# A language-model tower on one core: moving the gate product to slot 2, spreading B and C, and putting the low part ahead of the sums

## The chip, the core and the metric

The kernel runs on one core of one Trainium2 chip. The metric is the device time of one execution in microseconds (us). Before the change it is 608.01 us, the median of 3 runs (607.03 to 609.33).

The core has a matrix engine (PE), a vector engine (DVE), a scalar engine for functions of one value (ACT), a general engine (POOL) and a queue that only issues transfers (SP). Each works through its own list of instructions in program order, and they wait for each other by counters (semaphores).

## The reference

Two sequences of 1024 tokens (features D = 64) go through an embedding with a gate, four "mamba" blocks (two forward in time, two backward), and a mixture of small matrices. Nearly all time is in the mamba blocks:

```python
xi, z = split(x @ inproj.T, 2)
xi    = silu(causal_conv(xi) + convb)
dbc   = xi @ xproj.T                      # rank-4 part, Bm (16), Cm (16)
delta = softplus(dbc[:4] @ dtw.T + dtb)
h_t   = exp(delta * A) * h_(t-1) + (delta * xi) * Bm    # for 128 channels x 16 states
y     = sum_over_states(h * Cm) + Dp * xi
x     = x + (y * silu(z)) @ outw.T
```

`z` is the gate. It is used only once, when the states of a block have been summed.

## The kernel before

**Units and steps.** The work of the blocks is cut into 8 units: 4 blocks (index `i`) times the 2 sequences (index `b`); a unit is `(i, b)`. A unit has 16 steps (`STEPS`). A step `t` handles 8 channels times 16 states on the 128 partitions, 1024 positions in a row:

- SP loads the step sizes, spread over the partitions, from `dl_hbm` into `dta` (L564), three steps ahead.
- ACT makes the decay of it: `exp(scale * dta)` (L1018).
- PE spreads the inputs into a bank pair `u` with a selection matrix (L1781; two matmuls).
- DVE multiplies `u` by `brep`, the spread B (L1364), and runs the scan along time (L1382). In 3 of 16 steps ("fed" steps 3, 7, 11; in the first unit only 11) POOL does that product (L687) from a transfer, and DVE only scans (L1378).
- POOL multiplies the states by `crep`, the spread C (L682).
- PE adds the states up into `y`, in 4 batches of 4 steps and 2 halves (`sum_states`, L1754). It waits for POOL's last product of the batch (`hc_done`).
- At the end DVE multiplies `y` by `sz`, the gate after its silu (L1371).

**Slots.** `run_slots` writes the order out by hand. In slot `s` of a unit every engine issues its step part (PE: `u` of step `s+1`; ACT: the decay of step `s+1`; POOL: the product of step `s-1`; DVE: step `s`), and then `prepare(unit, s)`: a piece of the preparation of the *next* unit. So the preparation of the next unit shares the in-order lists with the steps of this one. In the first unit, slots -1 to 8 stand ahead of the loop and the preparation of unit (0, 1) is placed by the table `PREP_AT`: slot 5 takes piece 0, slot 6 piece 1, slot 7 pieces 3, 4, 5, slot 8 pieces 6, 7, 8.

**Preparation on PE and ACT.** PE has two banks for it, `low_bank` and `p_bank` (each 128 x 512); a product can't start until ACT has read what the bank held. `prep_mm` counts the products made, `prep_read` those read, and `prep_no` turns a kind of product (K_XI, K_DT, ...) into its number in that order. The argument `back` of `product` says how many numbers back the last reading of the same bank lies. Before the change, of each unit: slot 15 and 0 the convolution (L1551), slot 2 two products into `low_bank` that nobody reads (L1718), slot 3 the step sizes (K_DP), slots 6 and 7 the two halves of B, both through `low_bank`, slot 8 the two halves of the gate (K_Z, `low_bank` and `p_bank`), slots 10 and 11 the halves of C, both through `p_bank`, slots 13 and 14 the low part (K_LO: the input minus its rounded high part, L1740 and L1745; its first half waits for the cast of the high part on ACT, L984). ACT reads them: B in slots 7 and 8 and C in slots 11 and 12 (L976), the gate in slot 9 (L980) into `sz[b]`. In slot 1 of the unit's own steps ACT loads the table of silu, makes `xi` of the next unit (L952), then the silu of the gate in place in `sz` (L790), and loads the other table (L955).

**Step sizes.** ACT takes abs and relu from the banks (L963, L965), then exp and ln (L969, L971); POOL adds (`dl`, L507) and in slot 10 multiplies by `xi` (`uu`, L511). SP waits for L507 before it stores `dl` (L589) and goes on with the next load.

Other names: L1807 and L1813 are the output product of the previous unit into `p_bank`, L1677 is the line of all simple products (`product`), L1578 the first steps' `u`, L1797 the skip term, L484 the norm on POOL, `hi` and `lo` two 128 x 1024 tensors used for the first unit's high and low part (and again behind the last unit).

Of the kernel before, what the change touches and what calls it, by code (L numbers as in the profile page):

```python
# [77 lines left out]
    5: (0,), 6: (1,), 7: (3, 4, 5), 8: (6, 7, 8)}  # L78
# [6 lines left out]
K_XI, K_DT, K_DP, K_OUT, K_B, K_Z, K_MS, K_C, K_LO = range(9)  # L85
# [49 lines left out]
def first_no(i, b):  # L135

    return PER_BLOCK * i + (2 if b else -13)


def prep_no(unit, kind, k=0):
# [11 lines left out]
    if kind == K_OUT:  # L154

        return first_no(i + 1, b) + 5 - b
    at = {K_XI: k, K_DT: 2, K_DP: 3 - b + k, K_B: 6 - b + k, K_Z: 8 - b + k, K_C: (10 - b, 12 - b)[k],
          K_LO: 13 - b + k}[kind]
    if fixed and i == 0 and kind in (K_XI, K_DP):
        at += 1  # L160
# [60 lines left out]
def tower_kernel(nc, ids, table, wpack, outw, res, consts, spack, mpack, rows, lattice, out):  # L221
    with ExitStack() as ctx:
# [123 lines left out]
        c_gw = spare_lo  # L346
        gate_stack = [t[:, 0:T] for t in stack]
# [372 lines left out]
        def _(act):  # L720
# [67 lines left out]
            def silu_of_gate(unit):  # L788
                act.wait_ge(prep_read, prep_no(unit, K_Z, 1))
                nc.scalar.activation(sz[unit[1]], sz[unit[1]], ACT.Silu).then_inc(z_ready, 1)  # L790
# [151 lines left out]
            def prepare(unit, s):  # L942
# [13 lines left out]
                if s == 2 and b == 0:  # L956
                    act.wait_ge(prep_mm, prep_no(unit, K_DT))
                    nc.scalar.copy(w_dt[:, :], p_bank[:, 0:DI]).then_inc(prep_read, 1)
                if s == 4:
# [12 lines left out]
                for kind, dst, half, src, at in ((K_B, brep[b], 0, low_bank, 7), (K_B, brep[b], 1, low_bank, 8),  # L972
                                                 (K_C, crep[b], 0, p_bank, 11), (K_C, crep[b], 1, p_bank, 12)):
# [3 lines left out]
                if s == 9:  # L977
                    for half, src in enumerate((low_bank, p_bank)):
                        act.wait_ge(prep_mm, prep_no(unit, K_Z, half))
                        nc.scalar.copy(sz[b][:, half * H:(half + 1) * H], src[:, :]).then_inc(prep_read, 1)  # L980
# [530 lines left out]
        def _(pe):  # L1511
# [191 lines left out]
            def prepare(unit, s):  # L1703
# [4 lines left out]
                if s == 2 and b == 0:  # L1708
                    product(prep_no(unit, K_DT), p_bank[:, 0:DI], wraw[0:RANK, X4:X4 + DI],
                            wraw[0:RANK, DTW:DTW + DI])  # L1710
                if s == 3:
# [3 lines left out]
                if s == 2:  # L1715
                    pe.wait_ge(prep_read, prep_no(unit, K_XI, 1))
                    for _ in range(2):
                        nc.tensor.matmul(low_bank[:, :], ident, xi[b][:, 0:H], start=True, stop=True)  # L1718
                if s in (6, 7):
                    half = s - 6  # L1720
                    if b == 0:
                        pe.wait_ge(wx_in, 16 * i + 16)
                    product(prep_no(unit, K_B, half), low_bank[:, :], wraw[:, XB:XB + P], xi[b][:, half * H:(half + 1) * H],
# [336 lines left out]
```

## Time and profile before

| | |
|---|---|
| median of 3 runs | 608.01 us (607.03 to 609.33) |
| profiled execution, its own time | 606.94 us |
| its span, first to last instruction | 605.1 us |
| busy: DVE, POOL, PE, ACT | 530.9, 484.8, 456.6, 348.9 us |
| granted clock of PE, mean | 0.906 of full speed |

The page's table of slices says that from about 100 us to 500 us DVE is busy for 90% or more of every slice but a few, and POOL for about as much. The stretches are: 0 to 58 us the front (embedding, first convolution, first preparation), 58 to about 510 us the 8 units, then the mixture. A busy share of 98% is the most DVE shows when it never waits, since between two of its instructions lie about 0.1 us.

### The profile page before, as it was taken

The numbers are of one execution on the slowest core, as the hardware profiler recorded it, in microseconds if no ns is written. First come the engines' busy times: TensorE is split into PE (matmuls) and PEld (weight loads), VectorE is DVE, ScalarE is ACT, GpSimd is POOL, SyncE is SP. The second block draws the span as 40 slices with busy tenths as digits, with TensorE's granted clock in tenths as the row PEclk, the third lists the DMA queues.
The fourth block names the chain that finished last, engine by engine and source line by source line (L and its number), as shares of the span: only waits on it lengthen the run. The fifth ranks groups of instructions, "written<-read, shape, count | busy, mean of one in ns | idle before, by whom it ended". The sixth has DMA issues, their size and how long they took to land.

```text
span 605.1 us, 6563 instructions
## 1 busy us (share of the span) xinstructions
PE 456.6 (75%) x1880; PEld 169.7 (28%) x1880; DVE 530.9 (88%) x517; ACT 348.9 (58%) x492; POOL 484.8 (80%) x231
## 2 busy tenths in 40 slices
PE   4578877776497769767776985787579645999995
PEld 2246322231122213222221322122134212233432
DVE  5646896999979999999999999999999999689684
ACT  1348896786748568766856675686875432222121
POOL 5432678889978999899799989979989958476882
PEclk9988996899979879987997999799899956899998
DMA  7611986788957897797779788768978979038001
GB/s 112 36 62 46 232 200 172 190 195 192 240 141 194 218 227 182 188 239 182 182 195 252 182 198 218 190 170 196 232 181 209 233 183 242 9 89 209 0 2 35
DMA packets 32453, 100.60 MB, mean 166 GB/s; under 512 B 6192, under 2 KB 8240, under 8 KB 32304
## 3 DMA queue, kind: packets, MB, share of 16 engines
q1 hardware_dynamic: 31920, 99.82, 65.7%
q0 software_dynamic: 512, 0.53, 2.5%
q8 instruction: 10, 0.16, 0.1%
q14 instruction: 11, 0.09, 0.1%
HBM read 92.99 MB, written 6.29 MB: 164 GB/s over the span
## 4 chain that ended last, share of the span: by engine, by line
DVE 31%; PE 23%; issue 22%; ACT 8%; DMA 8%; POOL 6%; DVEq 1%; SPq 1%; POOLq 0%; ACTq 0%
DVE u L1364 13%; PE u L1956 8%; DVE arena L1382 8%; DMA arena<-dl_hbm 6%; DVE arena L1378 5%; POOL arena L682 5%; PE y L1754 3%; PE low_bank L1740 2%; PE u L1781 1%; POOL arena L654 1%; ACT arena L1018 1%; DVE arena L1371 1%; DMA blk<-in_mpack 1%; DMA arena<-in_table,idx_u 1%; PE u L1578 1%
## 5 line engine op out<-in xcount | busy, mean ns | idle before, releaser
L682 POOL TENSOR_TENSOR arena<-arena 128x1024 f32<-128x1024 f32 x128 | 301.4, 2366 | 42.5 <-DVE arena L1382 31.2
L1382 DVE TENSOR_TENSOR_SCAN arena<-arena,u 128x1024 f32<-128x1024 f32 x105 | 240.1, 2287 | 12.9 <-ACT arena L1018 1.6
L1018 ACT ACTIVATE arena<-arena,a_cur 128x1024 f32<-128x1024 f32 x103 | 117.2, 1145 | 42.4 <-DMA arena<-dl_hbm 41.1
L1781 PE MATMUL u<-stack,sel 128*128 128x512 f32 x202 | 81.6, 488 | 79.5 <-DVE arena L1382 64.8
L1364 DVE TENSOR_TENSOR u<-u,arena 128x1024 f32<-128x1024 f32 x105 | 127.1, 1210 | 13.7 <-PE u L1781 11.3
L1754 PE MATMUL y<-arena,cst 128*32 128x512 f32 x512 | 79.3, 720 | 16.6 <-POOL arena L682 16.6
L1781 PEld LDWEIGHTS u<-stack,sel 128*128 128x128 f32 x202 | 33.1, 202 | 149.5 <-DVE arena L1382 100.5
L1956 PE MATMUL u<-arena 128*64 128x512 f32 x256 | 59.1, 605 | 1.0 <-DVE arena L1504 1.0
L687 POOL TENSOR_TENSOR arena<-arena 128x1024 f32<-128x1024 f32 x23 | 54.4, 2367 | 0.0
L1378 DVE TENSOR_TENSOR_SCAN arena<-u,arena 128x1024 f32<-128x1024 f32 x23 | 52.2, 2270 | 0.0
L1018 ACT ACTIVATE u<-arena,a_cur 128x1024 f32<-128x1024 f32 x23 | 25.7, 1119 | 38.2 <-DVE arena L1382 36.2
L716 POOL TENSOR_TENSOR arena<-arena 128x1024 f32<-128x1024 f32 x12 | 28.3, 2366 | 14.3 <-PE u L1956 14.3
L716 POOL TENSOR_TENSOR arena<-arena,hn 128x1024 f32<-128x1024 f32 x12 | 28.3, 2369 | 8.5 <-PE u L1956 6.8
L1504 DVE TENSOR_TENSOR arena<-arena,y 128x1024 f32<-128x1024 f32 x20 | 23.7, 1217 | 10.6 <-PE u L1956 7.1
L1551 PE MATMUL p_bank<-arena 64*128 64x512 f32 x56 | 27.7, 614 | 4.9 <-ACT stack L990 3.6
L1551 PE MATMUL low_bank<-arena 64*128 64x512 f32 x56 | 27.7, 614 | 0.0
L1956 PEld LDWEIGHTS u<-arena 128*64 128x64 f32 x256 | 17.3, 138 | 36.8 <-issue 32.9
L1754 PEld LDWEIGHTS y<-arena,cst 128*32 128x32 f32 x512 | 12.8, 118 | 52.7 <-issue 27.7
L1504 DVE TENSOR_TENSOR arena<-arena,u 128x1024 f32<-128x1024 f32 x20 | 23.4, 1213 | 0.4 <-PE u L1956 0.4
L654 POOL DMA_INDIRECT arena<-in_table,idx_u x16 | 15.7, 984 | 8.1 <-issue 4.3
L1677 PE MATMUL p_bank<-arena,wraw 128*128 128x512 f32 x28 | 17.7, 718 | 5.4 <-ACT arena L976 5.4
L990 ACT CAST stack<-low_bank 64x512 fp32r<-64x512 f32 x14 | 8.1, 580 | 20.4 <-PE low_bank L1745 20.3
(391 smaller groups left out, 738.2 us busy)
## 6 DMA issues: line engine op xcount, KB each, us to landing
arena<-dl_hbm SPq DMA_DIRECT2D x126, 512.0 KB, 4.7
arena<-uu_hbm SPq DMA_DIRECT2D x23, 512.0 KB, 6.2
arena<-x_hbm SPq DMA_DIRECT2D x16, 512.0 KB, 11.7
dl_hbm<-arena SPq DMA_DIRECT2D x8, 512.0 KB, 5.4
wraw<-in_wpack SPq DMA_DIRECT2D x4, 385.5 KB
uu_hbm<-arena SPq DMA_DIRECT2D x16, 64.0 KB, 3.8
arena<-in_lattice SPq DMA_DIRECT2D x1, 1024.0 KB, 10.1
arena<-in_spack SPq DMA_DIRECT2D x1, 768.0 KB, 4.2
```

The costliest lines, as they stand in the source:

```text
L682: nc.gpsimd.tensor_tensor(hst[t % H_RING], hst[t % H_RING], crep[unit[1]], ALU.mult).then_inc(hc_done, 1)
L687: nc.gpsimd.tensor_tensor(hst[(s + 2) % H_RING], hst[(s + 2) % H_RING], brep[cur[1]], ALU.mult) \
L716: nc.gpsimd.tensor_tensor(zring[m % ZRING], x, scores, ALU.mult).then_inc(z_pool, 1)
L1018: nc.scalar.activation(decay, dta[t % A_RING], ACT.Exp, scale=a_cur[:, g:g + 1]).then_inc(dta_ready, 1)
L1364: nc.vector.tensor_tensor(u_pair[s % 2][:, :], u_pair[s % 2][:, :], brep[b], ALU.mult) \
L1378: nc.vector.tensor_tensor_scan(hst[s % H_RING], u_pair[s % 2][:, :], hst[s % H_RING], 0.0, ALU.mult, ALU.add).then_inc(scan_done, 1)
L1382: nc.vector.tensor_tensor_scan(hst[s % H_RING], dta[s % A_RING], u_pair[s % 2][:, :], 0.0, ALU.mult, ALU.add).then_inc(scan_done, 1)
L1504: nc.vector.tensor_tensor(zring[m % ZRING], x, scores[:, :], ALU.mult).then_inc(z_dve, 1)
L1551: last.append(nc.tensor.matmul(banks[half][:, cols], w_xi[r_, at:at + DI], xn_pk[r_, tap + cols.start:tap + cols.stop], start=(tap == 0), ...
L1754: last = nc.tensor.matmul(y_bank[half][32 * q:32 * q + 32, :], cst[:, SUM + m * 32:SUM + (m + 1) * 32], hst[t % H_RING][:, half * H:(half ...
L1781: last = nc.tensor.matmul(u_pair[t % 2][:, half * H:(half + 1) * H], sel[:, SEL + g * P:SEL + (g + 1) * P], stack[b][:, o:o + H], start=Tr ...
L1956: last = nc.tensor.matmul(lat_bank[b][half * D:(half + 1) * D, :], lat[:, n * D:(n + 1) * D], zring[m % ZRING][:, half * H:(half + 1) * H] ...
```

## The change

Four things are moved, one is taken out:

- The gate product (K_Z) is made in slot 2 rather than in slot 8; ACT reads it in slot 2 too, rather than in slot 9, and into `hi` (called `z_raw`) rather than `sz[b]`. The silu in slot 1 of the unit's own steps reads `hi` and writes `sz`.
- The second product of B goes to slot 8 and into `p_bank`, the first to slot 7; ACT reads them in slots 8 and 9.
- The second product of C goes from slot 11 to 12, its reading on ACT from slot 12 to 13.
- In slot 13 PE makes the first half of the low part ahead of the sum of batch 2, not behind it.
- The two unread products of slot 2 (L1718) are gone.
- Ahead of the loop, `PREP_AT` gives slot 6 pieces 1 and 2, slot 7 pieces 3 and 4, slot 8 pieces 5 to 8.

```diff
 SECOND_AT, PREP_AT = {0: (0,), 1: (1,), 2: (2,), 3: (3,), 4: (4,), 5: (5,)}, {
-    5: (0,), 6: (1,), 7: (3, 4, 5), 8: (6, 7, 8)}
+    5: (0,), 6: (1, 2), 7: (3, 4), 8: (5, 6, 7, 8)}
...
-    at = {K_XI: k, K_DT: 2, K_DP: 3 - b + k, K_B: 6 - b + k, K_Z: 8 - b + k, K_C: (10 - b, 12 - b)[k],
+    at = {K_XI: k, K_DT: 2, K_Z: 3 - b + k, K_DP: 5 - b + k, K_B: 8 - b + k, K_C: (10 - b, 12 - b)[k],
           K_LO: 13 - b + k}[kind]
...
+        z_raw = hi[:, :].bitcast(F32)
...
                 act.wait_ge(prep_read, prep_no(unit, K_Z, 1))
-                nc.scalar.activation(sz[unit[1]], sz[unit[1]], ACT.Silu).then_inc(z_ready, 1)
+                raw = sz[0] if isinstance(unit[0], int) and unit == (0, 0) else z_raw
+                nc.scalar.activation(sz[unit[1]], raw, ACT.Silu).then_inc(z_ready, 1)
...
+                if s == 2:
+                    if isinstance(i, int) and unit == (0, 1):
+                        act.wait_ge(stack_moved, 64)
+                    act.wait_ge(z_ready, w)
+                    for half, src in enumerate((low_bank, p_bank)):
+                        act.wait_ge(prep_mm, prep_no(unit, K_Z, half))
+                        nc.scalar.copy(z_raw[:, half * H:(half + 1) * H], src[:, :]).then_inc(prep_read, 1)
...
-                for kind, dst, half, src, at in ((K_B, brep[b], 0, low_bank, 7), (K_B, brep[b], 1, low_bank, 8),
-                                                 (K_C, crep[b], 0, p_bank, 11), (K_C, crep[b], 1, p_bank, 12)):
+                for kind, dst, half, src, at in ((K_B, brep[b], 0, low_bank, 8), (K_B, brep[b], 1, p_bank, 9),
+                                                 (K_C, crep[b], 0, p_bank, 11), (K_C, crep[b], 1, p_bank, 13)):
...
-                if s == 9:
-                    for half, src in enumerate((low_bank, p_bank)):
-                        act.wait_ge(prep_mm, prep_no(unit, K_Z, half))
-                        nc.scalar.copy(sz[b][:, half * H:(half + 1) * H], src[:, :]).then_inc(prep_read, 1)
...
+                if s == 2:
+                    if b == 0:
+                        pe.wait_ge(wz_scaled, 2 * i + 2)
+                    for half, dst in enumerate((low_bank, p_bank)):
+                        gate_product(unit, half, dst, 1 if b and not half else 2)
...
-                if s == 2:
-                    pe.wait_ge(prep_read, prep_no(unit, K_XI, 1))
-                    for _ in range(2):
-                        nc.tensor.matmul(low_bank[:, :], ident, xi[b][:, 0:H], start=True, stop=True)
-                if s in (6, 7):
-                    half = s - 6
+                if s in (7, 8):
+                    half = s - 7
...
-                if s == 8:
-                    if b == 0:
-                        pe.wait_ge(wz_scaled, 2 * i + 2)
-                    for half, dst in enumerate((low_bank, p_bank)):
-                        gate_product(unit, half, dst, 1 + half)
-                if s in (10, 11):
-                    half = s - 10
+                if s in (10, 12):
+                    half = s // 2 - 5
...
                     last.then_inc(prep_mm, 1)
+                    if s == 13:
+                        sum_states((i, 0) if b else (i - 1, 1), 2, 0)
...
-                if s >= 5 and s % 4 in (1, 2) and cur is not None:
+                if s >= 5 and s % 4 in (1, 2) and cur is not None and not (s == 13 and nxt is not None):
                     sum_states(cur, s // 4 - 1, s % 4 - 1)
```

Three places show the new order. Lines of the changed kernel are some 5 higher (L1784 is the old L1781, L1757 the old L1754, L1682 the old L1677, L1023 the old L1018). The first place is PE in slots 11 to 14 of a unit, first before:

```order
L1781 MATMUL u<-stack,sel 128x512 x2
L1676 REGISTER_ALU
L1677 MATMUL p_bank<-arena,wraw 128x512
L1777 REGISTER_ALU
L1781 MATMUL u<-stack,sel 128x512 x2
L1777 REGISTER_ALU
L1781 MATMUL u<-stack,sel 128x512 x2
L1754 MATMUL y<-arena,cst 32x512 x4
L1737 ISA
L1738 REGISTER_ALU
L1740 MATMUL low_bank<-arena,cst 64x512 x2
L1745 MATMUL low_bank<-stack,minus 128x512 x2
```

and with the change:

```order
L1784 MATMUL u<-stack,sel 128x512 x2
L1681 REGISTER_ALU
L1682 MATMUL p_bank<-arena,wraw 128x512
L1780 REGISTER_ALU
L1784 MATMUL u<-stack,sel 128x512 x2
L1738 ISA
L1739 REGISTER_ALU
L1741 MATMUL low_bank<-arena,cst 64x512 x2
L1746 MATMUL low_bank<-stack,minus 128x512 x2
L1757 MATMUL y<-arena,cst 32x512 x4
L1780 REGISTER_ALU
L1784 MATMUL u<-stack,sel 128x512 x2
```

The product of C is one `u` later, and the sum of batch 2 now stands between the low part and the `u` of step 15. The second place is ACT in slots 6 to 8 ahead of the loop (`a_cur` marks the decays, `bias` abs and relu), first before:

```order
L955 ACT_TABLE_LOAD
L1018 ACTIVATE arena<-arena,a_cur 128x1024
L963 ACTIVATE arena<-p_bank,bias 128x512
L965 ACTIVATE arena<-p_bank,bias 128x512
L963 ACTIVATE arena<-low_bank,bias 128x512
L965 ACTIVATE arena<-low_bank,bias 128x512
L969 ACTIVATE arena<-arena 128x1024
L971 ACTIVATE arena<-arena,cst 128x1024
L1018 ACTIVATE arena<-arena,a_cur 128x1024
L976 COPY arena<-low_bank 128x512 x2
```

and with the change:

```order
L957 ACT_TABLE_LOAD
L967 COPY hi<-low_bank 128x512
L967 COPY hi<-p_bank 128x512
L1023 ACTIVATE arena<-arena,a_cur 128x1024
L972 ACTIVATE arena<-p_bank,bias 128x512
L974 ACTIVATE arena<-p_bank,bias 128x512
L972 ACTIVATE arena<-low_bank,bias 128x512
L974 ACTIVATE arena<-low_bank,bias 128x512
L1023 ACTIVATE arena<-arena,a_cur 128x1024
L978 ACTIVATE arena<-arena 128x1024
L980 ACTIVATE arena<-arena,cst 128x1024
L985 COPY arena<-low_bank 128x512
```

The two copies of the gate stand ahead of the decay of step 8, and the decay of step 9 stands ahead of exp and ln. The third place is PE at the end of the part ahead of the loop (the last `u` but one, B and the gate), first before:

```order
L1781 MATMUL u<-stack,sel 128x512 x2
L1677 MATMUL low_bank<-arena,wraw 128x512 x2
L1677 MATMUL low_bank<-arena,w_z 128x512
L1677 MATMUL p_bank<-arena,w_z 128x512
L216 UNCONDITIONAL_BRANCH
L216 ISA
L1781 MATMUL u<-stack,sel 128x512 x2
```

and with the change:

```order
L1784 MATMUL u<-stack,sel 128x512 x2
L1682 MATMUL low_bank<-arena,wraw 128x512
L1682 MATMUL p_bank<-arena,wraw 128x512
L216 UNCONDITIONAL_BRANCH
L216 ISA
L1784 MATMUL u<-stack,sel 128x512 x2
```

Of four products ahead of the `u` of step 10, three of which went through `low_bank`, two are left, each with its own bank.

## Rows read from the trace of the kernel before

**Rows 1.** The page's first part: busy time, share of the span, instructions.

```profile
PE 456.6 (75%) x1880; PEld 169.7 (28%) x1880; DVE 530.9 (88%) x517; ACT 348.9 (58%) x492; POOL 484.8 (80%) x231
```

**Rows 2.** DVE's waits: who for whom, us in total, times, longest us.

```profile
DVE u L1364 <- PE u L1781: 11.3, 9, 4.2
```

**Rows 3.** Timeline of DVE: start us, length us, engine, line, operands [idle before <-releaser].

```profile
73.56 1.23 DVE L1364 TENSOR_TENSOR u<-u,arena 128x1024 f32<-128x1024 f32 x1 [0.41 <-PE u L1781]
...
89.04 2.29 DVE L1382 TENSOR_TENSOR_SCAN arena<-arena,u 128x1024 f32<-128x1024 f32 x1
...
94.02 2.29 DVE L1382 TENSOR_TENSOR_SCAN arena<-arena,u 128x1024 f32<-128x1024 f32 x1 [1.57 <-ACT arena L1018]
...
100.52 1.23 DVE L1364 TENSOR_TENSOR u<-u,arena 128x1024 f32<-128x1024 f32 x1 [4.21 <-PE u L1781]
...
104.06 2.26 DVE L1378 TENSOR_TENSOR_SCAN arena<-u,arena 128x1024 f32<-128x1024 f32 x1
...
172.01 1.23 DVE L1364 TENSOR_TENSOR u<-u,arena 128x1024 f32<-128x1024 f32 x1 [1.79 <-PE u L1781]
...
176.54 1.23 DVE L1364 TENSOR_TENSOR u<-u,arena 128x1024 f32<-128x1024 f32 x1 [0.91 <-PE u L1781]
...
227.23 1.23 DVE L1364 TENSOR_TENSOR u<-u,arena 128x1024 f32<-128x1024 f32 x1 [0.74 <-PE u L1781]
...
281.59 1.23 DVE L1364 TENSOR_TENSOR u<-u,arena 128x1024 f32<-128x1024 f32 x1 [0.90 <-PE u L1781]
...
390.60 1.23 DVE L1364 TENSOR_TENSOR u<-u,arena 128x1024 f32<-128x1024 f32 x1 [1.07 <-PE u L1781]
...
437.39 1.23 DVE L1364 TENSOR_TENSOR u<-u,arena 128x1024 f32<-128x1024 f32 x1 [0.27 <-PE u L1781]
```

**Rows 4.** Timeline of PE, slots 13 and 14 of unit (1, 1).

```profile
273.72 1.22 PE L1781 MATMUL u<-stack,sel 128*128 128x512 f32 x2 [2.73 <-DVE arena L1382]
276.29 1.93 PE L1754 MATMUL y<-arena,cst 128*32 128x512 f32 x8 [1.35 <-POOL arena L682]
278.16 1.98 PE L1740 MATMUL low_bank<-arena,cst 128*64 128x512 f32 x4
...
280.82 0.74 PE L1781 MATMUL u<-stack,sel 128*128 128x512 f32 x2
```

**Rows 5.** Timeline of ACT there: the cast of the high part.

```profile
272.03 1.04 ACT L984 CAST stack<-arena 64x1024 fp32r<-64x1024 f32 x1
```

**Rows 6.** Timeline of PE, slots 13 and 14 of unit (0, 1).

```profile
165.83 1.94 PE L1754 MATMUL y<-arena,cst 128*32 128x512 f32 x8 [1.85 <-POOL arena L682]
...
170.75 1.22 PE L1781 MATMUL u<-stack,sel 128*128 128x512 f32 x2
```

**Rows 7.** Timeline of PE, end of the part ahead of the loop.

```profile
94.51 2.08 PE L1677 MATMUL low_bank<-arena,wraw 128*128 128x512 f32 x2 [2.51 <-ACT arena L976]
...
99.27 1.22 PE L1781 MATMUL u<-stack,sel 128*128 128x512 f32 x2
```

**Rows 8.** Timeline of ACT there.

```profile
87.37 1.15 ACT L1018 ACTIVATE arena<-arena,a_cur 128x1024 f32<-128x1024 f32 x1
...
91.80 1.15 ACT L971 ACTIVATE arena<-arena,cst 128x1024 f32<-128x1024 f32 x1
92.86 1.13 ACT L1018 ACTIVATE arena<-arena,a_cur 128x1024 f32<-128x1024 f32 x1
```

**Rows 9.** Timeline of POOL there.

```profile
93.03 2.35 POOL L507 TENSOR_TENSOR arena<-arena 128x1024 f32<-128x1024 f32 x1 [2.80 <-ACT arena L971]
...
97.63 2.36 POOL L687 TENSOR_TENSOR arena<-arena 128x1024 f32<-128x1024 f32 x1
```

**Rows 10.** Timeline of ACT in unit (2, 0): the decay of step 4.

```profile
294.66 1.13 ACT L1018 ACTIVATE arena<-arena,a_cur 128x1024 f32<-128x1024 f32 x1
```

**Rows 11.** Timeline of DVE there: the scan of step 4.

```profile
300.30 2.29 DVE L1382 TENSOR_TENSOR_SCAN arena<-arena,u 128x1024 f32<-128x1024 f32 x1
```

**Rows 12.** PE by stretch around the unread products: busy, granted clock, DMA.

```profile
290.60:294.50 3.90, 3.88 (x21) 1.00 0.61 165
```

More of the change, by code:

```diff
@@ L82 @@
 Q = H // 2
-K_XI, K_DT, K_DP, K_OUT, K_B, K_Z, K_MS, K_C, K_LO = range(9)
+K_XI, K_DT, K_Z, K_DP, K_OUT, K_B, K_MS, K_C, K_LO = range(9)
 YZ = 0
@@ L154, in prep_no @@
     if kind == K_OUT:
-        return first_no(i + 1, b) + 5 - b
-    at = {K_XI: k, K_DT: 2, K_DP: 3 - b + k, K_B: 6 - b + k, K_Z: 8 - b + k, K_C: (10 - b, 12 - b)[k],
+        return first_no(i + 1, b) + 7 - b
+    at = {K_XI: k, K_DT: 2, K_Z: 3 - b + k, K_DP: 5 - b + k, K_B: 8 - b + k, K_C: (10 - b, 12 - b)[k],
           K_LO: 13 - b + k}[kind]
-    if fixed and i == 0 and kind in (K_XI, K_DP):
+    if fixed and i == 0 and kind in (K_XI, K_Z, K_DP):
         at += 1
@@ L1714, in prepare @@
                                 xi[b][:, half * H:(half + 1) * H], back=1 if half == 0 else 2)
-                if s == 2:
-                    pe.wait_ge(prep_read, prep_no(unit, K_XI, 1))
-                    for _ in range(2):
-                        nc.tensor.matmul(low_bank[:, :], ident, xi[b][:, 0:H], start=True, stop=True)
-                if s in (6, 7):
-                    half = s - 6
+                if s in (7, 8):
+                    half = s - 7
                     if b == 0:
                         pe.wait_ge(wx_in, 16 * i + 16)
-                    product(prep_no(unit, K_B, half), low_bank[:, :], wraw[:, XB:XB + P], xi[b][:, half * H:(half + 1) * H],
-                            1 if half or isinstance(i, int) and i == 0 else 2)
-                if s == 8:
-                    if b == 0:
-                        pe.wait_ge(wz_scaled, 2 * i + 2)
-                    for half, dst in enumerate((low_bank, p_bank)):
-                        gate_product(unit, half, dst, 1 + half)
-                if s in (10, 11):
-                    half = s - 10
+                    product(prep_no(unit, K_B, half), (low_bank, p_bank)[half][:, :], wraw[:, XB:XB + P],
+                            xi[b][:, half * H:(half + 1) * H], 1 if half == 0 and isinstance(i, int) and i == 0 else 2)
+                if s in (10, 12):
+                    half = s // 2 - 5
                     product(prep_no(unit, K_C, half), p_bank[:, :], wraw[:, XC:XC + P], xi[b][:, half * H:(half + 1) * H],
```

## The prediction

> **What bounds the kernel now.** I read the busy shares first: DVE is busy for 88% of the span and POOL for 80% [rows 1]. The 8 units are DVE's. So what counts is where DVE still waits, and the list of its waits has one that matters: 9 waits of together 11.3 us for the spread inputs `u` of PE [rows 2]. DVE's timeline places them [rows 3]: 4.21 us at step 10 of unit (0, 0), 1.79 and 0.91 us at step 15 of unit (0, 1) and at the step behind it, 0.27 us at step 13 of (3, 0), 0.41 us at step 4 of (0, 0), which the change doesn't touch, and four of 0.74 to 1.07 us at step 15 of the units (1, 0), (1, 1), (2, 0) and (2, 1) (the first, the second and the last stand there). One more, 1.57 us at step 9 of unit (0, 0), is for a decay of ACT. Together 12.5 us lie in reach; a forecast is a count of how many of these end, and of what is late next.
>
> **Step 15: the low part ahead of the sum.** PE waits 1.35 us for POOL's product of step 11 and starts the sum at 276.29. Behind it stand the low part at 278.16 and `u` of step 15 at 280.82 [rows 4]; DVE gets it at 281.59, 0.90 us late [rows 3]. The low part waits for nothing of that product. It needs the cast of the high part, which ends at 272.03 + 1.04 = 273.07 [rows 5], and comes behind `u` of step 14, which ends at 273.72 + 1.22 = 274.94. It takes 280.82 - 278.16 = 2.66 us, so ahead of the sum it ends at 277.6. The sum then takes 1.9 us, to 279.5, and `u` 0.74 us, to 280.2. DVE wants it at 281.59 - 0.90 = 280.69. The wait ends, with 0.5 us to spare, and next in line is POOL itself: its release would put `u` at 276.25 + 1.9 + 0.7 = 278.9. So the four waits go: 11.3 less the other five is 3.71 us. What is queued behind the low part, should its cast be late, is the sum and `u` of step 15; the cast has 1.9 us of cover. Bounds: 0 (the new sum ends as late as the old) and -3.71.
>
> In unit (0, 1) all of this runs slowly: from the sum at 165.83 to `u` at 170.75 are 4.92 us, of which the low part takes 4.92 - 1.87 = 3.05 [rows 6]. The 1.85 us of waiting ahead of the sum put the end of `u` of step 14 at 163.98. Low part to 167.0, sum to 168.9, `u` to 170.1, and DVE wants it at 172.01 - 1.79 = 170.2: the 1.79 us go. The next `u` reaches DVE at 176.54, 5.8 us behind the start of this one; now it is 168.9 + 5.8 = 174.7, and that is the gain to keep: 176.54 - 174.7 = 1.9 us, out of 2.70. I take -1.9, between 0 and -2.7. At step 13 of unit (3, 0) the second product of C stood ahead of `u` and waited for ACT to read its bank; it now stands behind it: -0.27, or nothing.
>
> **Ahead of the loop.** B, B and the gate go through `low_bank` one after the other: the second B at 94.51 has waited 2.51 us for ACT, and `u` of step 10 starts only at 99.27 [rows 7]. Now each half of B has its own bank. I walk through the new order with the durations of the rows. ACT is done with its table at 87.37, and then makes the decay of step 8 [rows 8]. Now the gate's two copies come first, about 0.5 us each, so this decay ends at 89.5 rather than at 88.4, and DVE's scan of step 8, at 89.04 before [rows 3], is 0.5 us later. The step sizes on PE wait for the copies too; abs and relu, which lie between 88.4 and 90.7 ahead of exp and ln, now fill 89.5 to 91.8. The decay of step 9 comes next and ends at 92.9, not at 94.0: scan 9 starts at 93.0 instead of 94.02. Both halves of B are made by 93.9 and `u` of step 10 by 94.7; DVE wants it at 95.3, and its decay ends at 96.9. Step 10 is some 5 us early.
>
> But exp and ln stand behind all that: ln ends at 95.1 rather than at 91.80 + 1.15 = 92.95. POOL's addition L507 waits for it (2.80 us, to 93.03), and its list goes on without a gap over one product to the fed product of step 11, which ends at 97.63 + 2.36 = 99.99 [rows 9]. That moves to 102.1. DVE, done with step 10 at 99.2, waits there for 2.9 us, a new wait, and starts scan 11 at 102.1 instead of 104.06 [rows 3]. Of 5.8 us of waits (4.21 + 1.57) 1.9 are won. POOL is then 2.1 us behind its old place up to step 11's product, which now ends near 111.4; low part ahead, the sum and `u` of step 15 follow by 114.0 and DVE wants them at 115, so the 1.9 hold. SP's load for step 12 stands behind a store that waits for L507, so it is issued at 97.5 at best, not at 95.4; DVE scans step 12 at 105.6, which leaves 8 us for load and decay: nothing. Bounds of this term: 0 (POOL's lag costs 2 us more) and -5.8 (it is hidden).
>
> **The rest of a unit.** The gate's copies in slot 2 put 1.1 us ahead of the decay that ACT starts at 294.66 [rows 10]; it would end at 296.9, and DVE's scan needs it at 300.30 [rows 11]. Slot 9 gives the 1.1 us back. Nothing; without that cover 1.1 us a unit. The second half of C has a `u` ahead of it and is first used in the next unit: nothing. SP's loads and the fed products keep their places.
>
> **The unread products.** In the stretch that holds them and little else PE is busy for 3.88 of 3.90 us, and the granted clock is 1.00 [rows 12], the higher level (2.4 GHz). They take 2 us, the gate's pair in their place 1.1. Taking them out frees PE where DVE waits for nothing: 0. The Trainium skill ("TensorE: Matmul & The Clock Gate", "What's actually happening") says that the default state is throttled and activity releases it: with less work in slot 2 the matmuls of slots 3 to 6 could fall to the lower level. The row agrees that a busy PE has the high clock; what it does without these products no row here shows. By that rule the sum would be that of the third rival.
>
> **The sum.** -3.7 - 1.9 - 0.3 - 1.9 = -7.8 us. On the profiled execution, 606.94 us, that is 599.1; the median of the runs is 1.07 us above it, and 608.01 - 7.8 = 600.2. I predict 600.2.
>
> **The rivals.**
> - POOL's lag ahead of the loop is hidden and all waits go: 608.0 - 12.5 = 595.5. For it: with `u` ready DVE could go on. Against it: ln, L507 and the fed product are one chain [rows 8, 9]. Chance 0.12, up to 597.5.
> - The waits change hands. The lag eats the gain ahead of the loop and in unit (0, 1) too; what is left is 3.7 + 0.3: 604. For it: POOL, busy for 80%, already decides when the sum of step 11 starts [rows 4]. Against it: 1.8 us lie between that and the need (278.9 against 280.69). Chance 0.2, from 602.8 to 605.5.
> - Slower, by the clock. Without the unread products the granted clock falls to its lower level (1.2 GHz) in slots 3 to 6, where `u`, skip, sums and output product fill PE. A `u` took 1.22 us in one place and 0.74 in another [rows 4]; if a stretch of 4 us becomes one of 8 and slack takes half of the rest, DVE loses 2 us a unit, 14 in 7: 608 + 14 - 8 = 614. It decides from 1.2 us a unit on. Chance 0.04.
> - It does nothing that can be measured: `u` of step 15 is as late behind the sum as it was behind the low part, and POOL's lag takes the rest: 607. Against it: the 1.35 us in which PE has nothing to do [rows 4]. Chance 0.05.
>
> **How the numbers follow.** The forecast, 597.5 to 602.8, has 0.59. The range that leaves out 2 in 10 is 596 to 604.5: most of the second rival, part of the first. Within 0.5% (605 to 611; about what a measurement of this kernel can tell from no change) are the fourth rival and the upper edge of the second, 0.08. Slower 0.04, faster 0.88.
>
> **What would show it.** In the new profile DVE no longer waits for `u` at step 15 of units (1, 0) to (2, 1); it waits some 3 us for POOL at scan 11, from 99 to 102; ln on ACT ends near 95; the low part lies ahead of the sum, and the sum starts within 1.5 us of POOL's release. The prediction is wrong if step 15 still waits, if scan 11 starts at 99 or at 104, or if the clock in slots 3 to 6 is below 1.00.

## The result and the profile after

The changed kernel runs in 600.10 us (median of 4, 599.83 to 600.48), against 607.52 us of the kernel before in the same comparison (4 runs, 606.84 to 609.33): 0.9881 of it, 95% interval 0.9862 to 0.9900. The median falls by 7.4 us. The profiled execution took 600.22 us (before 606.94), 6.7 us less. The prediction was 600.2 us.

The busy time of every engine is within 2 us of what it was [rows 1], but for PE's weight loads (169.7 us before); the page's first part now reads:

```profile
PE 458.5 (77%) x1856; PEld 174.9 (29%) x1856; DVE 530.8 (89%) x517; ACT 350.4 (59%) x492; POOL 484.1 (81%) x231
```

So DVE does the same work with fewer gaps. Its waits (who for whom, us in total, times, longest us), against 11.3 us for `u` before [rows 2]:

```profile
DVE arena L1383 <- POOL arena L688: 3.4, 1, 3.4
...
DVE u L1369 <- PE u L1784: 1.3, 4, 0.4
...
DVE arena L1387 <- ACT arena L1023: 1.1, 3, 0.7
```

11.3 us in 9 waits have become 1.3 us in 4, and a new wait of 3.4 us for POOL has come. For ACT's decays DVE waits 1.1 us in 3, before 1.6 us in 1. DVE's timeline places them (columns as in [rows 3]; 58.41 is the first multiplication of the units, at 57.91 before):

```profile
58.41 1.23 DVE L1369 TENSOR_TENSOR u<-u,arena 128x1024 f32<-128x1024 f32 x1 [1.42 <-PE u L1583]
...
97.11 2.29 DVE L1387 TENSOR_TENSOR_SCAN arena<-arena,u 128x1024 f32<-128x1024 f32 x1 [0.24 <-ACT arena L1023]
102.83 2.29 DVE L1383 TENSOR_TENSOR_SCAN arena<-u,arena 128x1024 f32<-128x1024 f32 x1 [3.43 <-POOL arena L688]
...
116.10 1.23 DVE L1369 TENSOR_TENSOR u<-u,arena 128x1024 f32<-128x1024 f32 x1 [0.44 <-PE u L1784]
...
276.83 1.23 DVE L1369 TENSOR_TENSOR u<-u,arena 128x1024 f32<-128x1024 f32 x1 [0.35 <-PE u L1784]
...
437.49 1.23 DVE L1369 TENSOR_TENSOR u<-u,arena 128x1024 f32<-128x1024 f32 x1 [0.30 <-PE u L1784]
```

Unit (0, 1) and three of the four others have no wait at step 15 any more. Scan 10 starts at 97.11, with no wait for `u` ahead of it (that was 4.21 us), and scan 11 waits 3.43 us for POOL. The wait at 116.10, step 15 ahead of the loop, and the one at 437.49, step 15 of unit (3, 0), are new; small ones remain.

The chain that now holds scan 11 is read from ACT and POOL. First ACT: ln, then the decays of steps 12 and 13, and the cast of the high part:

```profile
94.41 1.15 ACT L980 ACTIVATE arena<-arena,cst 128x1024 f32<-128x1024 f32 x1
...
103.33 1.15 ACT L1023 ACTIVATE arena<-arena,a_cur 128x1024 f32<-128x1024 f32 x1 [4.23 <-DMA arena<-dl_hbm]
...
107.71 1.15 ACT L1023 ACTIVATE arena<-arena,a_cur 128x1024 f32<-128x1024 f32 x1 [1.51 <-DMA arena<-dl_hbm]
108.76 1.03 ACT L989 CAST stack<-arena 64x1024 fp32r<-64x1024 f32 x1
```

Then POOL there:

```profile
95.64 2.37 POOL L508 TENSOR_TENSOR arena<-arena 128x1024 f32<-128x1024 f32 x1 [5.15 <-ACT arena L980]
...
100.29 2.33 POOL L688 TENSOR_TENSOR arena<-arena 128x1024 f32<-128x1024 f32 x1
```

ln ends at 95.56; the addition L508 has waited 5.15 us for it, and the fed product that scan 11 reads ends at 102.62. SP's queue waits for the same addition, to store what it makes, and the loads for steps 12 and 13 stand behind:

```profile
98.04 0.34 SPq L590 DMA_DIRECT2D dl_hbm<-arena  x1
98.60 0.52 SPq L565 DMA_DIRECT2D arena<-dl_hbm  x1
...
102.62 1.23 SPq L565 DMA_DIRECT2D arena<-dl_hbm  x2
```

That is what ACT waits for at 103.33 and 107.71, and the cast stands behind these decays: it ends at 109.79. PE shows the rest:

```profile
93.87 1.03 PE L1784 MATMUL u<-stack,sel 128*128 128x512 f32 x2
...
108.69 1.22 PE L1784 MATMUL u<-stack,sel 128*128 128x512 f32 x2 [0.59 <-DVE arena L1387]
109.92 1.98 PE L1741 MATMUL low_bank<-arena,cst 128*64 128x512 f32 x4
...
112.98 1.94 PE L1757 MATMUL y<-arena,cst 128*32 128x512 f32 x8
114.84 1.22 PE L1784 MATMUL u<-stack,sel 128*128 128x512 f32 x2
```

`u` of step 10, which began at 99.27 [rows 7], begins at 93.87. The low part begins right behind `u` of step 14, which had waited for DVE's scan of step 12; the cast is done 0.1 us earlier. All of it runs at the lower level of the clock (a `u` of 1.22 us, a sum of 1.94): `u` of step 15 is there at 116.06, and DVE was ready at 115.66.

Slots 13 and 14 of unit (1, 1), to be laid beside [rows 4]:

```profile
269.50 1.22 PE L1784 MATMUL u<-stack,sel 128*128 128x512 f32 x2 [1.47 <-DVE arena L1387]
270.65 1.98 PE L1741 MATMUL low_bank<-arena,cst 128*64 128x512 f32 x4
...
273.70 1.94 PE L1757 MATMUL y<-arena,cst 128*32 128x512 f32 x8
275.57 1.22 PE L1784 MATMUL u<-stack,sel 128*128 128x512 f32 x2
```

PE's gap of 1.35 us for POOL is filled by the low part. And unit (0, 1), to be laid beside [rows 6]:

```profile
163.93 1.98 PE L1741 MATMUL low_bank<-arena,cst 128*64 128x512 f32 x4
...
166.99 1.54 PE L1757 MATMUL y<-arena,cst 128*32 128x512 f32 x8
168.46 0.73 PE L1784 MATMUL u<-stack,sel 128*128 128x512 f32 x2
```

Here the granted clock rises in the middle of the sum, and `u` ends at 169.2; before it ended at 172.0.

**Where the 6.7 us of the profiled executions come from.** I cut both traces at DVE's first multiplication of the units, and at its multiplication of `y` (L1371 before, L1376 after) at the end of unit (0, 0), of unit (3, 0) and of the last unit. To the first cut it takes 57.91 us before and 58.41 after (+0.5); from there to the end of unit (0, 0) 72.93 and 71.97 (-0.96); over the next six units 327.83 and 321.31 (-6.52); over the last unit 58.87 both times; behind it 87.56 and 87.84 (+0.28). That adds up to the difference of the spans, 605.1 - 598.4. In the six units the waits for `u` fall from 6.68 to 0.65 us, which is 6.03 of the 6.52; the rest is gaps too short for the profile to name. These are two single executions, and the stretches themselves move from one execution of a kernel to the next: in the two later profiles of the changed kernel (e5 and e11 below) the first of them takes 71.98 and 74.08 us, the six units 321.61 and 320.80, the last unit 60.88 and 58.87. In e11 DVE waits 2.19, 0.34 and 0.56 us between 75 and 87 us, where the profile above has one wait of 0.18. So the gain of the six units repeats within a microsecond, and the 0.96 us ahead of the loop need not.

### The profile page after: what moved, and what is told of

It is laid out like the page before. It is cut to its first block, busy times and chain, and to the rows that moved or that the text cites. A ratio compares the mean times of both kernels' runs of the same rounds, so it can differ in the third digit from the quotient of the medians.

```text
span 598.4 us, 6519 instructions
## 1 busy us (share of the span) xinstructions
PE 458.5 (77%) x1856; PEld 174.9 (29%) x1856; DVE 530.8 (89%) x517; ACT 350.4 (59%) x492; POOL 484.1 (81%) x231
## 4 chain that ended last, share of the span: by engine, by line
DVE 26%; issue 24%; POOL 20%; PE 19%; DMA 6%; ACT 3%; SPq 1%; DVEq 1%; POOLq 0%; ACTq 0%
POOL arena L683 14%; DVE u L1369 9%; PE u L1959 8%; DVE arena L1387 8%; DVE arena L1383 3%; DMA arena<-dl_hbm 3%; POOL arena L688 2%; POOL arena L508 2%; PE y L1757 1%; POOL arena L655 1%; DMA arena<-in_table,idx_u 1%; PE u L1784 1%; DMA blk<-in_mpack 1%; PE u L1583 1%; PE low_bank L1741 1%
## 5 line engine op out<-in xcount | busy, mean ns | idle before, releaser
L683 POOL TENSOR_TENSOR arena<-arena 128x1024 f32<-128x1024 f32 x128 | 300.9, 2364 | 33.1 <-DVE arena L1387 22.4
L1784 PE MATMUL u<-stack,sel 128*128 128x512 f32 x202 | 90.5, 534 | 84.1 <-DVE arena L1387 61.2
L1023 ACT ACTIVATE arena<-arena,a_cur 128x1024 f32<-128x1024 f32 x103 | 117.5, 1148 | 52.0 <-DMA arena<-dl_hbm 50.6
L1784 PEld LDWEIGHTS u<-stack,sel 128*128 128x128 f32 x202 | 36.6, 221 | 167.5 <-DVE arena L1387 108.8
L1757 PE MATMUL y<-arena,cst 128*32 128x512 f32 x512 | 73.6, 673 | 8.5 <-POOL arena L683 8.5
L688 POOL TENSOR_TENSOR arena<-arena 128x1024 f32<-128x1024 f32 x23 | 54.3, 2360 | 0.0
L1023 ACT ACTIVATE u<-arena,a_cur 128x1024 f32<-128x1024 f32 x23 | 25.7, 1118 | 35.3 <-DVE arena L1387 30.0
L717 POOL TENSOR_TENSOR arena<-arena 128x1024 f32<-128x1024 f32 x12 | 28.3, 2364 | 14.3 <-PE u L1959 14.3
L1682 PE MATMUL p_bank<-arena,wraw 128*128 128x512 f32 x42 | 28.2, 761 | 0.9 <-ACT arena L985 0.9
L1757 PEld LDWEIGHTS y<-arena,cst 128*32 128x32 f32 x512 | 12.5, 116 | 43.7 <-issue 29.3
L508 POOL TENSOR_TENSOR arena<-arena 128x1024 f32<-128x1024 f32 x7 | 16.5, 2359 | 5.1 <-ACT arena L980 5.1
## 6 DMA issues: line engine op xcount, KB each, us to landing
arena<-x_hbm SPq DMA_DIRECT2D x16, 512.0 KB, 11.3
```

The costliest lines, as they stand in the source:

```text
L683: nc.gpsimd.tensor_tensor(hst[t % H_RING], hst[t % H_RING], crep[unit[1]], ALU.mult).then_inc(hc_done, 1)
L688: nc.gpsimd.tensor_tensor(hst[(s + 2) % H_RING], hst[(s + 2) % H_RING], brep[cur[1]], ALU.mult) \
L717: nc.gpsimd.tensor_tensor(zring[m % ZRING], x, scores, ALU.mult).then_inc(z_pool, 1)
L1023: nc.scalar.activation(decay, dta[t % A_RING], ACT.Exp, scale=a_cur[:, g:g + 1]).then_inc(dta_ready, 1)
L1757: last = nc.tensor.matmul(y_bank[half][32 * q:32 * q + 32, :], cst[:, SUM + m * 32:SUM + (m + 1) * 32], hst[t % H_RING][:, half * H:(half ...
L1784: last = nc.tensor.matmul(u_pair[t % 2][:, half * H:(half + 1) * H], sel[:, SEL + g * P:SEL + (g + 1) * P], stack[b][:, o:o + H], start=Tr ...
```

## The experiments

Each comparison is with the kernel before on the same chip. e1 to e8 ran on one chip, e9 to e12 on another. A ratio is an estimate over all runs of both kernels and need not be the quotient of the two medians (for e1 that quotient is 0.9922).

**e1: the low part alone.** The kernel before, with two edits of the change:

```diff
                     last.then_inc(prep_mm, 1)
+                    if s == 13:
+                        sum_states((i, 0) if b else (i - 1, 1), 2, 0)
...
-                if s >= 5 and s % 4 in (1, 2) and cur is not None:
+                if s >= 5 and s % 4 in (1, 2) and cur is not None and not (s == 13 and nxt is not None):
```

> The kernel before, with only the low part put ahead of the sum of batch 2 in slot 13. Theory (each wait of DVE has its own cause, and the low part behind the sum causes those at step 15): the waits at step 15 of units (0,1) to (2,1) and the one behind the first go, 1.79 + 0.91 + 0.74 + 0.90 + 1.00 + 1.07 = 6.4 us, of which the changed kernel kept 0.35: ratio to before 0.990, 6 us less. The waits of 1.57 and 4.21 us ahead of the loop stay. Rival (it needs the second half of C out of slot 11, or the unread products away, to have room on PE): less than 3 us, ratio above 0.995.

Measured: 601.72 us, ratio 0.9893 (0.9849 to 0.9936). Ahead of the loop the waits of 1.56 and 4.22 us stand as before (72.64 us from the first cut to the second), the six units take 322.28 us. That is 5.55 of the 6.52 us, so most of the loop's gain is this edit's. What is left of the waits in one unit shows its limit:

```profile
376.54 1.22 PE L1783 MATMUL u<-stack,sel 128*128 128x512 f32 x2 [2.61 <-DVE arena L1382]
377.70 1.98 PE L1740 MATMUL low_bank<-arena,cst 128*64 128x512 f32 x4
...
380.75 1.93 PE L1756 MATMUL y<-arena,cst 128*32 128x512 f32 x8
382.61 1.22 PE L1783 MATMUL u<-stack,sel 128*128 128x512 f32 x2
```

`u` ends 7.3 us after the one of step 14 began, and DVE waits 0.36 us: where this whole stretch runs at the lower clock, low part and sum don't quite fit. A second wait, 0.86 us for the next `u`, stands behind it; the changed kernel has none there.

**e2: everything but the low part.** The changed kernel without those two edits.

> The changed kernel, with the low part behind the sum again; gate, B, C and the unread products as changed. Theory: the waits for u at step 15 are back, some 6 us, and only the part ahead of the loop is left of the gain: 1 to 2 us less than before, ratio 0.997 to 0.999. Rival (spreading the products over the slots is what frees step 15): most of the 7.4 us stays, ratio below 0.992.

Measured: 606.98 us, ratio 1.0022 (0.9992 to 1.0051). Gate, B and C in new places, and the unread products gone, bring nothing by themselves, not even the 1 to 2 us that were expected. The stretch ahead of the loop takes 74.74 us, 1.81 more than before. DVE there:

```profile
100.94 2.29 DVE L1383 TENSOR_TENSOR_SCAN arena<-u,arena 128x1024 f32<-128x1024 f32 x1 [3.42 <-POOL arena L688]
116.23 1.23 DVE L1369 TENSOR_TENSOR u<-u,arena 128x1024 f32<-128x1024 f32 x1 [2.46 <-PE u L1782]
120.59 1.23 DVE L1369 TENSOR_TENSOR u<-u,arena 128x1024 f32<-128x1024 f32 x1 [0.74 <-PE u L1782]
```

and PE between them:

```profile
110.05 1.94 PE L1755 MATMUL y<-arena,cst 128*32 128x512 f32 x8 [2.03 <-POOL arena L683]
111.91 1.98 PE L1741 MATMUL low_bank<-arena,cst 128*64 128x512 f32 x4
...
114.97 1.22 PE L1782 MATMUL u<-stack,sel 128*128 128x512 f32 x2
```

The sum waits for POOL, and the low part and `u` of step 15 stand behind it; 2.46 + 0.74 us are given back. POOL's lag is only part of that. Counted from DVE's first multiplication (56.42 here), the sum starts at 53.63, before at 53.14. But low part and `u` took 1.70 and 0.73 us there before, at the higher level of the clock, and take 3.06 and 1.22 here. So of the time by which `u` is later, 0.49 us are the lag and 1.85 the clock, in this one profile. In unit (0, 1), also with the sum first, this kernel has one wait of 0.67 us and e3 one of 0.59, where the profile before has 1.79 and 0.91: part of what the change won there was not lost in every execution of the old order.

**e3 and e4: the unread products.** e3 is the kernel before without them, e4 the changed kernel with them:

```diff
                 if s == 2:
-                    pe.wait_ge(prep_read, prep_no(unit, K_XI, 1))
-                    for _ in range(2):
-                        nc.tensor.matmul(low_bank[:, :], ident, xi[b][:, 0:H], start=True, stop=True)
```

> The kernel before without the two unread products of slot 2. Theory: PE has time there and nobody waits for it, so the time is the same within 0.5 us, whatever the clock does. Rival (they hold the clock up): granted clock below 1.00 in slots 3 to 6, and 1 us or more a unit lost, ratio above 1.01. Second rival (they delay the step sizes and so POOL): 1 to 2 us less.

> The changed kernel with the two unread products back in slot 2, ahead of the gate product. Theory: 2 us more for PE in slot 2; in the loop nobody waits for it; ahead of the loop, in slot 6, they stand ahead of the gate and so ahead of step sizes, ln, L508 and the fed product of step 11, and cost up to 2 us once: 600.1 to 602. Rival (the clock was lower without them and that was costing): less than 600.1.

Measured: e3 604.64 us, ratio 0.9974 (0.9947 to 1.0001); e4 600.90, ratio 0.9904 (0.9869 to 0.9939), beside 602.69 for the changed kernel as it is (e5). Neither says that the products are worth anything in time. In the old order the median without them is 1.8 us lower, which is what the second rival had, but the interval reaches 1; in the changed order it is 1.8 us lower with them. Of the clock more is said below.

**e5 and e11: the changed kernel again**, on the chips of e1 to e8 and of e9 to e12, since e6 to e8 and e9 are edits of it.

> The changed kernel as it is, for comparison on the same chip: about 0.988 of before.

> The changed kernel as it is, for comparison in this call: 0.988 to 0.993 of before.

Measured: 602.69 us, ratio 0.9928 (0.9909 to 0.9947), and 601.08 us, ratio 0.9926 (0.9897 to 0.9955): by the medians 3.8 and 4.9 us rather than 7.4. The gain of the first comparison is the largest of three, and 0.988, expected for e5, lies outside its interval.

**e6: ln where it was.** The cause of POOL's lag, taken away:

```diff
-    5: (0,), 6: (1, 2), 7: (3, 4), 8: (5, 6, 7, 8)}
+    5: (0,), 6: (1, 2), 7: (3, 4, 5), 8: (6, 7, 8)}
```

> The changed kernel, but ahead of the loop exp and ln stand in slot 7 again, ahead of the decay of step 9 (PREP_AT 7: pieces 3, 4, 5). Theory (the new wait of 3.4 us at scan 11 is the chain ln, L508, one product, fed product): ln ends 1.05 us earlier, so does the fed product, and scan 11 starts 1.0 to 1.1 us earlier; the decay of step 9 is 2.1 us later, DVE waits for it and for nothing more, and the wait for POOL shrinks from 3.4 to near 0.5. Time 1 us less than the changed kernel. Rival (POOL's wait is for its own backlog or for the transfer of the fed step): scan 11 stays, DVE's new wait at step 9 is lost, time the same or 1 us more.

Measured: 600.60 us, ratio 0.9897 (0.9877 to 0.9917), 2.1 us less than e5 on the same chip. From the first cut to the second it takes 70.22 us, the changed kernel 71.97 (e5: 71.98). The waits on DVE:

```profile
96.74 2.29 DVE L1387 TENSOR_TENSOR_SCAN arena<-arena,u 128x1024 f32<-128x1024 f32 x1 [2.35 <-ACT arena L1023]
102.94 2.29 DVE L1383 TENSOR_TENSOR_SCAN arena<-u,arena 128x1024 f32<-128x1024 f32 x1 [0.41 <-POOL arena L688]
```

The decay of step 9 stands behind exp and ln again and costs 2.35 us, but POOL is 0.41 us late rather than 3.43. Scan 11 starts 43.41 us after the first multiplication, in the changed kernel 44.42: 1.0 us, as expected. So POOL's lag was the ordering of ln against one decay. Of the rest of the 1.75 us, 0.44 is the wait at step 15, which is gone too. There the clock differs: the low part again starts right behind `u` of step 14 and takes 3.05 us, but the clock rose in the sum behind it, and `u` took 0.73 us rather than 1.22. Whether the edit brought that is not shown.

**e7: the addition later.** In every unit POOL's addition goes from slot 7 to 9, SP's store from 8 to 9, and SP's loads of weights from 9 to 10:

```diff
-            if s == 7:
+            if s == 9:
                 eng.wait_ge(dt_log, w + 1)
...
-                if s == 8:
+                if s == 9:
                     sp.wait_ge(dt_made, w + 1)
```

> The changed kernel, with POOL's addition L508 moved from slot 8 to slot 9, behind the product of step 8 and the fed product; the store of dl on SP moves to slot 9, behind the load of step 12, and the weights' loads to slot 10. Theory: POOL no longer idles 5 us for ln; the fed product is ready near 97, DVE's wait of 3.4 us at scan 11 is gone, and 1.5 to 3.4 us of it are kept: 597 to 598.5 where the changed kernel has 600.1, ratio to before 0.983 to 0.986. What may take part of it: the load of step 13 behind the later store and weights. In the loop nothing changes, since POOL does the same work and L508 has 8 us of cover there. Rival (POOL's total work bounds the first units): the wait comes back at step 15, as with the low part behind the sum, and the time is that of the changed kernel.

Measured: 606.62 us, ratio 0.9986 (0.9967 to 1.0005). It missed what both theories had for it. The wait for POOL ahead of the loop is gone (69.45 us from the first cut to the second), but the six units take 328.04 us. In unit (1, 1), SP first:

```profile
262.86 0.34 SPq L590 DMA_DIRECT2D dl_hbm<-arena  x1
263.31 2.18 SPq L565 DMA_DIRECT2D arena<-dl_hbm  x3
```

ACT, 5 us later, with a decay that a load of this series feeds:

```profile
268.35 1.15 ACT L1023 ACTIVATE arena<-arena,a_cur 128x1024 f32<-128x1024 f32 x1 [3.83 <-DMA arena<-dl_hbm]
```

PE, with the low part that needs the cast behind that decay:

```profile
270.57 1.97 PE L1741 MATMUL low_bank<-arena,cst 128*64 128x512 f32 x4 [0.93 <-ACT stack L989]
```

And DVE at step 15:

```profile
276.75 1.23 DVE L1369 TENSOR_TENSOR u<-u,arena 128x1024 f32<-128x1024 f32 x1 [1.26 <-PE u L1784]
```

The store waits for the addition in SP's queue, the loads behind it are late, so is the decay that reads one of them, so is the cast behind that decay, and PE, which has the low part first now, holds the sum and `u` back. Of the 1.26 us, 0.9 are PE's wait for the cast; the rest is what unit (1, 1) of the changed kernel shows too (0.35). That the new order made the cast matter, and that with the sum first it would have cost less, is my reading; no run puts this edit on the old order.

**e8: the second half of C back** in slot 11 (ACT: 12).

> The changed kernel, with the second product of C back in slot 11 and its reading in slot 12. Theory: a wait of 0.3 us at step 13 of unit (3,0) is back and nothing else: 0.3 us more than the changed kernel. Rival (the spreading of C is what keeps the bank and PE free at steps 12 to 15): 0.5 us a unit or more, 3 us in all.

Measured: 602.47 us, ratio 0.9911 (0.9890 to 0.9932), and e5 602.69: no difference. The 0.3 us that were expected are too little for 7 runs to show. The profiled execution took 610.05 us, the six others 600.24 to 602.84, so I read no times from it.

**e9: the fed product of step 11 ahead of the addition** on POOL, ahead of the loop and in the units (i, 0) (shortened):

```diff
+                if s == 8 and isinstance(cur[0], int) and cur == (0, 0):
+                    feed(cur, 11)
```

> The changed kernel, with POOL's fed product of step 11 one place earlier: ahead of the loop it stands in slot 8 ahead of the addition L508, in the loop's units (i,0) ahead of the product of step 8; nothing on SP moves. Theory: the wait of 3.4 us for POOL at scan 11 is gone ahead of the loop and nothing comes in the loop, because the addition and SP's store keep their place there: 3 us less than the changed kernel in this call, ratio 0.983 to 0.989. Rival (POOL's addition a little late holds back the low part, and with it u of step 15, as when the addition was moved for all units): the wait moves to step 15 and under 1.5 us are won.

Measured: 601.32 us, ratio 0.9895 (0.9854 to 0.9937), against 601.08 for e11: nothing gained. DVE ahead of the loop:

```profile
104.91 2.29 DVE L1393 TENSOR_TENSOR_SCAN arena<-arena,u 128x1024 f32<-128x1024 f32 x1 [1.80 <-ACT arena L1029]
109.60 2.29 DVE L1393 TENSOR_TENSOR_SCAN arena<-arena,u 128x1024 f32<-128x1024 f32 x1 [1.28 <-ACT arena L1029]
116.81 1.23 DVE L1375 TENSOR_TENSOR u<-u,arena 128x1024 f32<-128x1024 f32 x1 [1.41 <-PE u L1790]
```

And PE, with the low part behind the cast:

```profile
110.63 1.98 PE L1747 MATMUL low_bank<-arena,cst 128*64 128x512 f32 x4 [2.16 <-ACT stack L995]
```

The 3.43 us for POOL and the 0.44 at step 15 are gone, and 4.49 us stand in their place: ACT waits for the loads behind SP's store, which waits for the addition. The store goes out 39.7 us after the first multiplication, in the changed kernel 39.6; only DVE is earlier there, and meets the late loads. That is what the rival had: the wait moves on, and less than 1.5 us are won. The addition has two dependants, the fed product behind it on POOL and SP's queue; sparing one leaves the other. With e6 this leaves ln as the cause, since there both come earlier.

**e10 and e12: the low part alone again, and with the unread products gone too.** e10 is e1's kernel, e12 adds e3's edit.

> The kernel before with only the low part ahead, again, beside the changed kernel on one chip. Theory (of the change's parts only this one pays, and what the rest wins ahead of the loop is partly the new wait): within 2 us of the changed kernel. Rival (the other parts pay 2 to 3 us of their own): more than 2 us above it.

> The kernel before with the low part ahead and without the two unread products of slot 2; gate, B and C as before. Theory: the time of the low part alone, within 1 us. Rival (the unread products hold back slots 3 to 6 of every unit, which shows once step 15 is free): 1 to 2 us less than the low part alone.

Measured: 603.74 us, ratio 0.9944 (0.9911 to 0.9978), and 601.52, ratio 0.9916 (0.9893 to 0.9939); the whole change (e11) 0.9926. The low part alone brought 0.9893 on one chip and 0.9944 on the other, the whole 0.9928 and 0.9926. The intervals overlap in every pair: the times don't tell whether the other edits add anything to it. By the letter of what was expected, both theories missed: e10's median is 2.7 us above that of e11, which is its rival's side (more than 2), and e12's is 2.2 us below e10's, where the theory had 1 and the rival up to 2. The single profiles lean the same way. The six units take 322.28, 323.67 and 322.29 us in e1, e10 and e12, and 321.31, 321.61 and 320.80 in the three of the changed kernel. In e10 each wait of 0.35 us for `u` of step 15 has a second of 0.79 to 0.89 behind it, as in e1; in the changed kernel none has. Why the clock rises sooner there is not shown.

## Why the prediction held, step by step

**The low part ahead of the sum (-3.7): right, 0.35 us short.** PE's gap is filled and the wait goes in three of the four units; 0.35 us stay in (1, 1), so the sign "if step 15 still waits" came in one unit of four. The prediction had 0.5 us to spare because it took the low part at 2.66 us and `u` at 0.74 from [rows 4], where the clock rose in the middle. In the new order the same stretch stays at the lower level longer: 3.05, 1.94 and 1.22 us, so that `u` ends 7.3 us after the start of step 14's, not 6.5. The low part and the last `u` are the terms that were sized too small. e1 and e2, the edit alone and all but the edit (601.72 and 606.98 us), show that the gain is this edit's.

**Unit (0, 1) (-1.9): right in sign, too small.** Both waits are gone, 2.70 us (how much of them the old order loses varies, see e2). I walked the stretch at the slow durations of [rows 6], and the clock rose inside the sum. The two mis-sized terms are of opposite sign and have one cause, durations copied from a place with another clock.

**Step 13 of (3, 0) (-0.27):** the wait is gone, but 0.30 us stand two steps later, so the net is nothing. The wait of 0.26 or 0.27 us is in the profile of every kernel with the second half of C in slot 11 (before, e1, e3, e10, e12) and in none of those with it in slot 12 whose times are read here; the edit by itself, e8, is no different in time.

**Ahead of the loop (-1.9): half of it, -0.96, in the profiles compared.** The walk held up to scan 11. Counted from the first multiplication of the units, ln was to end at 37.2 us and scan 11 to start at 44.2 (102.1 - 57.91); they did so at 37.15 and 44.42, and scan 11 before at 46.15. DVE waited 3.43 us for POOL (2.9). The step that failed is the next one: "low part ahead, the sum and `u` of step 15 follow by 114.0 and DVE wants them at 115, so the 1.9 hold." DVE wanted `u` within 0.2 us of when predicted, but it came at 116.06, which is 115.6 on the clock of the prediction: 0.44 us of waiting. Another 0.33 us is spread over short gaps of DVE up to the end of the unit.

The cause is again the clock. From the start of `u` of step 14 to the end of that of step 15 it takes 7.37 us here, 7.29 in unit (1, 1). The late cast is not the cause, though the chain above leads to it. In unit (1, 1) the low part starts 1.15 us behind the start of `u` of step 14, and here 1.23: the cast can have cost 0.08 us. e11, the same kernel, settles it. ACT there (DVE stands 2.1 us further on than in the profile above, the cast 2.2):

```profile
109.94 1.15 ACT L1023 ACTIVATE arena<-arena,a_cur 128x1024 f32<-128x1024 f32 x1 [1.58 <-DMA arena<-dl_hbm]
111.00 1.03 ACT L989 CAST stack<-arena 64x1024 fp32r<-64x1024 f32 x1
```

and PE:

```profile
112.16 1.97 PE L1741 MATMUL low_bank<-arena,cst 128*64 128x512 f32 x4
...
115.80 0.73 PE L1784 MATMUL u<-stack,sel 128*128 128x512 f32 x2
```

The low part starts 1.37 us behind the start of `u` of step 14, later than above, because of the cast. But the clock rises before it is done, `u` is there at 116.53, and DVE, which wants it at 117.7, does not wait. Where the loads are later still (e7), or DVE is earlier (e9), the cast does bind: PE waits for it 0.93 and 2.16 us. So the prediction's "nothing" for SP's load was nearly right for this kernel, and would not have been for these two.

**The unread products (0): right in time.** But one of the prediction's own signs of being wrong, a clock below 1.00 in slots 3 to 6, did come. The next rows are the 14 us from DVE's multiplication of `y` on, which are about slots 3 to 6, in unit (1, 1) (stretch, its length, busy time of PE, PE's weight loads, DVE, ACT and POOL, then the granted clock, the third number from the end). The kernel before:

```profile
241.31:255.31 14.00, 10.76 (x39) 3.53 (x39) 13.69 (x10) 10.14 (x13) 11.89 (x6) 1.00 0.76 187
```

the changed one:

```profile
237.09:251.09 14.00, 11.99 (x37) 4.74 (x37) 13.69 (x10) 10.64 (x13) 12.14 (x6) 0.79 0.78 188
```

and e4, the changed one with the products:

```profile
237.26:251.26 14.00, 9.81 (x37) 3.15 (x37) 13.69 (x10) 10.85 (x14) 12.20 (x6) 1.00 0.77 187
```

In this stretch of the six units from (0, 1) to (3, 0) the granted clock is 1.00 in the kernel before. In the three profiles of the changed kernel it lies between 0.76 and 1.00, and below 1.00 in four or five of the six. In e4 it is 1.00, once 0.99. The old places of gate, B and C show the same: with the low part ahead, always 1.00 in e10 and but once in e1, and below 1.00 in five of six without the products (e12); with the sum first, below 1.00 in three of six without them (e3). So the unread products do hold the clock up in these slots, as the rival said, though a mean of 0.79 or 0.88 is a part of a stretch at the lower level and not the whole. Of e3, e4 and e12 there is one profile each. DVE is busy for 13.69 us in all three rows: PE is slower there and has slack, and DVE doesn't see it. The rival failed at its second half. The trace agrees in direction with the rule of the Trainium skill that was weighed ("TensorE: Matmul & The Clock Gate", "What's actually happening"); that section says nothing of the time, and the time went down. Over all units the granted clock is 0.90 before, 0.87 with the change and 0.88 in e4, which loses it elsewhere.

**The rivals.** That all waits go (595.5) failed at the chain ln, addition, fed product, as argued; e6 shows part of what it held. That the waits change hands (604) was half right ahead of the loop. In e2 the whole gain there is gone once the sum stands first, 0.49 us of it by POOL's lag and most of it by the clock, for which this rival had no term. The two repeats, 0.9928 and 0.9926, times 608.0 are 603.6 and 603.5, which lies in that rival's band though inside the range: the mechanisms agree with the forecast's, but that the measured 600.10 falls on the single figure of 600.2 is partly luck: the executions compared first gave the largest of three gains, and two terms missed in opposite directions.

**The best version** is e6, the change with ln ahead of the decay of step 9: 0.9897 (0.9877 to 0.9917) against 0.9928 (0.9909 to 0.9947) for the change on the same chip, by one comparison of 6 runs each, and the intervals overlap.

## What to carry to other kernels

Filling the gap in front of a waiting instruction with work that stands behind it was worth more here than freeing banks; but whatever is put first must have its own inputs safely early, and these include everything ahead of the producer in an in-order queue (here load, decay, cast). When an edit delays an instruction, list all its dependants, the DMA queue's wait among them, before costing the delay at nothing: e9 moved one dependant of the addition and met the other, e7 moved the store and met the cast behind it. And walk a moved stretch of matmuls twice, with the durations of either clock level: the difference between the two walks (0.8 us in 7) was more than the margin (0.5). An instruction that ends just before the next one starts is not yet its cause: see what else it stood behind, and look at a second profile of the same kernel.

## What the runs showed that I had not expected

- Kernels spread more in the later comparisons than in the first: e9 ran from 596.27 to 602.17 us, e10 from 598.84 to 607.61, against 599.83 to 600.48 for the 4 first runs of the change. With 12 runs e10's interval is still 0.9911 to 0.9978.
- The granted clock fell from a mean of 0.906 to 0.883 over the span while the kernel became faster by 1.2%.
- The front, which no edit touches, moved the first cut by up to 3 us: 57.91, 58.41, 57.99 (e1), 56.42 (e2), 59.53 (e6). The stretches move as well: the one ahead of the loop took 71.97, 71.98 and 74.08 us in three profiles of the changed kernel, 72.64 and 74.37 in the two of the low part alone. Neither a single profile's total nor such a stretch can be read to 1 us; a wait with its releaser can.
